# Tile FFN: tokens as the loaded operand of the down products, candidates with the grid entry outside

**Profiler page.** How to read it: one execution, slowest core, us unless ns; L and a number is a source line. 1 busy time by engine, 2 the same in 40 slices (tenths; PEclk the granted TensorE clock), 3 DMA queues, 4 the chain that set the end, 5 groups by cost and what they waited for, 6 DMA issues and landing times. The chain is left out here.

```text
span 2437.3 us, 25758 instructions
## 1 busy us (share of the span) xinstructions
PE 1695.5 (70%) x6717; PEld 923.3 (38%) x6757; DVE 1703.3 (70%) x2945; ACT 744.2 (31%) x3414; POOL 1209.4 (50%) x1117
## 2 busy tenths in 40 slices
PE   6797898589233999929399954880089992168883
PEld 3343344444122555615144532330034441156661
DVE  8999953977872221243499999886879998747784
ACT  4138734421000111101177776761000001024441
POOL 0077777830076677713277776650045550255552
PEclk9899998599656999969799999995579996555555
DMA  4000000000052566420488888874079990176773
GB/s 147 0 2 2 2 2 1 2 5 1 20 188 88 183 213 209 130 87 27 162 279 289 275 274 264 252 221 62 0 246 311 308 310 24 35 258 236 261 273 106
DMA packets 139856, 350.59 MB, mean 144 GB/s; under 512 B 36015, under 2 KB 36271, under 8 KB 139338
## 3 DMA queue, kind: packets, MB, share of 16 engines
q0 software_dynamic: 69760, 178.12, 24.3%
q1 hardware_dynamic: 69978, 171.09, 20.1%
HBM read 290.84 MB, written 58.28 MB: 143 GB/s over the span
## 5 line engine op out<-in xcount | busy, mean ns | idle before, releaser
L600 POOL DMA_INDIRECT edge_low<-final_low,l_low_at x264 | 304.4, 1153 | 205.4 <-DVE l_low_at L889 125.2
L422 POOL DMA_INDIRECT edge_final<-final_low,final_at_i x264 | 267.7, 1014 | 265.6 <-PEq L262 138.6
L1495 POOL DMA_INDIRECT score_left<-gat_left,k_src_i x272 | 303.1, 1114 | 146.9 <-issue 64.8
L1615 ACT ACTIVATE score_spare<-score_prod 128x65 f32<-128x65 f32 x1088 | 262.7, 243 | 64.9 <-DVE score_prod L1659 64.6
L1598 PE MATMUL score_z<-gats_nxr,score_hot 128*128 x790 | 196.3, 388 | 110.7 <-DVE score_prod L1655 97.7
L1811 POOL DMA_INDIRECT agg_left<-gat_left,k_src_i x136 | 133.5, 981 | 237.8 <-ACTq L1794 138.0
L1844 PE MATMUL agg_acc<-agg_wx,agg_to 128*128 128x512 f32 x544 | 236.6, 598 | 0.0
L1615 ACT ACTIVATION_READ_ACCUMULATOR score_spare<-score_prod 128x1 f32 x1088 | 203.4, 187 | 0.0
L1655 DVE TENSOR_TENSOR score_prod<-score_left,score_z 128x1024 f32<-128x1024 f32 x136 | 165.4, 1216 | 42.4 <-issue 21.8
L1824 DVE TENSOR_TENSOR agg_wx<-agg_left,gat_alpha 128x1024 f32<-128x1024 f32 x136 | 165.7, 1219 | 6.8 <-DMA agg_left<-gat_left,k_src_i 6.8
L1659 DVE TENSOR_TENSOR score_prod<-score_prod,gats_att 128x1024 f32<-128x1024 f32 x136 | 165.5, 1217 | 0.0
(11 more groups left out here) (529 smaller groups left out, 3254.9 us busy)
## 6 DMA issues: line engine op xcount, KB each, us to landing
gat_kept<-score_left SPq DMA_DIRECT2D x68, 520.0 KB, 4.5
agg_left<-gat_kept SPq DMA_DIRECT2D x68, 520.0 KB, 4.4
moew_w<-in_L_ffn_W SPq DMA_DIRECT2D x16, 2048.0 KB
sig_w<-in_tile_table SPq DMA_DIRECT2D x8, 2048.0 KB, 16.7
score_row<-edge_local SPq DMA_DIRECT2D x34, 256.0 KB, 5.2
tile_out<-tile_y SPq DMA_DIRECT2D x24, 256.0 KB, 2.3
score_left<-gat_left,k_src_i POOLq DMA_INDIRECT x272, 4.7
edge_low<-final_low,l_low_at POOLq DMA_INDIRECT x264, 2.1
```

The lines of the kernel that those rows point to most:

```text
L422: pool.indirect_dma_start(out=self.table, out_offset=bass.IndirectOffsetOnAxis(ap=self.at_i[:, c:c + 1], axis=0), in_=self.low[:, c, :], i ...
L600: pool.indirect_dma_start(out=low_t, out_offset=bass.IndirectOffsetOnAxis(ap=low_at[:, c:c + 1], axis=0), in_=low[:, c, :], in_offset=None ...
L1495: pool.indirect_dma_start(out=left[:, n % RING, u, :], out_offset=None, in_=table, in_offset=bass.IndirectOffsetOnAxis(ap=k.src_i[:, LOT * ...
L1615: i = act.activation(spare[:, h, :], prod[:, n % PRODS, 1, h, :], ACT.Copy, accum_out=alpha[:, out(n, 1)][:, h:h + 1])
```

**Timings so far.**

| what | value |
|---|---|
| median of 3 runs | 2436.08 us (2432.24 to 2438.66) |
| profiled execution, own time | 2439.01 us |
| its span | 2437.3 us |
| PE, DVE, ACT, POOL busy over the span | 70%, 70%, 31%, 50% |
| first turn_in of the tile FFN, last bring | 2149.15 us, 2406.43 us |
| granted clock, stretch 2292.00 to 2295.80 (a down product) | 0.94 |
| granted clock, stretch 2301.50 to 2308.40 (the next down product) | 0.50 |
| stretch 2270 to 2310: PE, DVE, ACT, POOL busy of 40 us | 32.44, 31.27, 16.51, 23.06 us |
| the same stretch, DMA | share 0.78, 270 GB/s |

**Reference program.**

```python
h = jnp.einsum('nd,nhd->nh', xf, Wd[tidx])             # down, 512 -> 128
hn = jax.nn.sigmoid(h)
idx = jnp.clip((hn * GRID).astype(jnp.int32), 0, GRID - 1)
base = jnp.take_along_axis(spline_bases[tidx], idx[..., None], axis=-1)[..., 0]
slope = jnp.take_along_axis(spline_slopes[tidx], idx[..., None], axis=-1)[..., 0]
local_pos = hn * GRID - idx.astype(h.dtype)
hs = base + slope * local_pos
y = jnp.einsum('nh,ndh->nd', hs, Wu[tidx]) * scale[tidx][:, None]   # up, 128 -> 512
return x + y.reshape(B, S, D)
```

**Modification.** The down product takes a block of 32 turned tokens as the loaded operand (128x32) and streams the 128 columns of the weights; its result has tokens in rows, in a new bank. ScalarE copies it to SBUF, and TensorE transposes it into the bank that the sigmoid reads. The candidates lie as grid entry, base or slope, token, with the token innermost; every predicated copy, the fill and the spline sum index them so.

```diff
@@ -2240,10 +2240,11 @@
         w = m.sb("w", [P, R4, LB, ROW])
         x = m.sb("x", [P, R4, D])
         xt = m.sb("xt", [P, 2, KD, P])
+        hr = m.sb("hr", [P, 2, P])
         hn = m.sb("hn", [P, R4, P])
         over = m.sb("over", [P, 2, BITS, P])
         left = m.sb("left", [P, 2, P])
-        cand = room.rearrange("p c n -> p (c n)").rearrange("p (b t f g) -> p b t f g", b=2, t=P, f=2)
+        cand = room.rearrange("p c n -> p (c n)").rearrange("p (b g f t) -> p b g f t", b=2, t=P, f=2)
         spline = m.sb("spline", [P, 2, P])
         slope = m.sb("slope", [P, P])
         hs = m.sb("hs", [P, 2, P])
@@ -2251,12 +2252,17 @@
         tb = [m.ps(f"tb{i}", [P, D]) for i in range(2)]
         hb = [m.ps(f"hb{i}", [P, D]) for i in range(2)]
         yb = [m.ps(f"yb{i}", [P, D]) for i in range(2)]
+        rb = [m.ps(f"rb{i}", [P, D]) for i in range(2)]
+        rowed, copied = m.sem("rowed"), m.sem("copied")
         w_got = [m.sem(f"w_got{i}") for i in range(R4)]
         x_got = [m.sem(f"x_got{i}") for i in range(R4)]
         stored = [m.sem(f"stored{i}") for i in range(2)]
         turned, laid, hidden, squashed, filled, splined, scaled, summed, brought, steps = (m.sem(q) for q in (
             "turned", "laid", "hidden", "squashed", "filled", "splined", "scaled", "summed", "brought", "steps"))
         blk = lambda u: slice(u * BT, (u + 1) * BT)
+        HG = GRID // 2
+        side = lambda n, u, s: w[:, n % R4, u, W_BASE:W_BASE + 2 * GRID].rearrange("p (f g) -> p g f", f=2)[
+            :, s * HG:(s + 1) * HG, :].unsqueeze(3).broadcast_to([P, HG, 2, BT])
 
         with nc.Block() as block:
             @block.gpsimd
@@ -2296,11 +2302,18 @@
                     pe.wait_ge(w_got[n % R4], 16 * LB * (n // R4 + 1))
                     pe.wait_ge(laid, n + 1)
                     if n >= 2:
+                        pe.wait_ge(copied, n - 1)
+                    for u in range(LB):
+                        for c in range(KD):
+                            i = pe.matmul(rb[n % 2][blk(u), 0:P], xt[:, n % 2, c, blk(u)], w[:, n % R4, u, c * P:(c + 1) * P],
+                                          start=(c == 0), stop=(c == KD - 1), tile_position=(0, u * BT))
+                    i.then_inc(rowed, 1)
+
+                def upright(n):
+                    pe.wait_ge(copied, n + 1)
+                    if n >= 2:
                         pe.wait_ge(squashed, n - 1)
-                    for u in range(LB):
-                        i = accumulate(pe, hb[n % 2][:, blk(u)], [
-                            (w[:, n % R4, u, c * P:(c + 1) * P], xt[:, n % 2, c, blk(u)]) for c in range(KD)])
-                    i.then_inc(hidden, 1)
+                    pe.transpose(hb[n % 2][:, 0:P], hr[:, n % 2, :], k.ident[:, :]).then_inc(hidden, 1)
 
                 def up(n):
                     pe.wait_ge(scaled, n + 1)
@@ -2313,22 +2326,32 @@
                 turn_in(0)
                 turn_in(1)
                 down(0)
+                upright(0)
                 turn_in(2)
                 down(1)
+                upright(1)
                 for n in range(NL):
                     if n + 3 < NL:
                         turn_in(n + 3)
                     if n + 2 < NL:
                         down(n + 2)
                     up(n)
+                    if n + 2 < NL:
+                        upright(n + 2)
 
             @block.scalar
             def _(act):
                 def lay(n):
                     act.wait_ge(turned, n + 1)
                     if n >= 2:
+                        act.wait_ge(rowed, n - 1)
+                    act.activation(xt[:, n % 2, :, :].rearrange("p c t -> p (c t)"), tb[n % 2][:, :], ACT.Copy).then_inc(laid, 1)
+
+                def row(n):
+                    act.wait_ge(rowed, n + 1)
+                    if n >= 2:
                         act.wait_ge(hidden, n - 1)
-                    act.activation(xt[:, n % 2, :, :].rearrange("p c t -> p (c t)"), tb[n % 2][:, :], ACT.Copy).then_inc(laid, 1)
+                    act.activation(hr[:, n % 2, :], rb[n % 2][:, 0:P], ACT.Copy).then_inc(copied, 1)
 
                 def squash(n):
                     act.wait_ge(hidden, n + 1)
@@ -2340,7 +2363,7 @@
                     if n >= 2:
                         act.wait_ge(splined, n - 1)
                     for u in range(LB):
-                        i = act.activation(cand[:, n % 2, blk(u), :, :], lower(n, u), ACT.Copy)
+                        i = act.activation(cand[:, n % 2, :, :, blk(u)], side(n, u, 0), ACT.Copy)
                     i.then_inc(filled, 1)
 
                 def scale(n):
@@ -2357,29 +2380,28 @@
                     if n >= 2:
                         act.wait_ge(stored[n % 2], 16 * (n // 2))
                     act.activation(y[:, n % 2, :], yb[n % 2][:, :], ACT.Copy).then_inc(brought, 1)
-                lower = lambda n, u: w[:, n % R4, u, W_BASE:W_BASE + 2 * GRID].rearrange("p (f g) -> p f g", f=2)[
-                    :, :, 0:GRID // 2].unsqueeze(1).broadcast_to([P, BT, 2, GRID // 2])
                 lay(0)
                 lay(1)
+                row(0)
                 squash(0)
                 fill(0)
                 lay(2)
+                row(1)
                 squash(1)
                 fill(1)
                 for n in range(NL):
                     if n + 3 < NL:
                         lay(n + 3)
                     if n + 2 < NL:
-                        squash(n + 2)
+                        row(n + 2)
                     scale(n)
                     if n + 2 < NL:
+                        squash(n + 2)
                         fill(n + 2)
                     bring(n)
 
             @block.vector
             def _(dve):
-                upper = lambda n, u: w[:, n % R4, u, W_BASE:W_BASE + 2 * GRID].rearrange("p (f g) -> p f g", f=2)[
-                    :, :, GRID // 2:GRID].unsqueeze(1).broadcast_to([P, BT, 2, GRID // 2])
                 c = Chain(dve, steps)
                 have = {}
 
@@ -2395,7 +2417,7 @@
 
                 def mask(n, level, tok, width):
                     count = tok.stop - tok.start
-                    return over[:, n % 2, level, tok].bitcast(I32).unsqueeze(2).unsqueeze(3).broadcast_to([P, count, 2, width])
+                    return over[:, n % 2, level, tok].bitcast(I32).unsqueeze(1).unsqueeze(1).broadcast_to([P, width, 2, count])
                 for j in range(2 * BITS):
                     bit(0, j)
                 dve.wait_ge(steps, have[0, 2 * BITS - 1])
@@ -2404,29 +2426,29 @@
                     ahead = (lambda j: bit(n + 1, j)) if n + 1 < NL else (lambda j: None)
                     dve.wait_ge(filled, n + 1)
                     for u in range(LB):
-                        first = c.mark(dve.copy_predicated(cand[:, b, blk(u), :, :], mask(n, 0, blk(u), GRID // 2), upper(n, u)))
+                        first = c.mark(dve.copy_predicated(cand[:, b, :, :, blk(u)], mask(n, 0, blk(u), HG), side(n, u, 1)))
                         if u == LB - 1:
                             ahead(0)
                     dve.wait_ge(steps, first)
                     every = slice(0, P)
-                    second = c.mark(dve.copy_predicated(cand[:, b, :, :, 0:4], mask(n, 1, every, 4), cand[:, b, :, :, 4:8]))
+                    second = c.mark(dve.copy_predicated(cand[:, b, 0:4, :, :], mask(n, 1, every, 4), cand[:, b, 4:8, :, :]))
                     ahead(1)
                     ahead(2)
                     dve.wait_ge(steps, second)
-                    third = c.mark(dve.copy_predicated(cand[:, b, :, :, 0:2], mask(n, 2, every, 2), cand[:, b, :, :, 2:4]))
+                    third = c.mark(dve.copy_predicated(cand[:, b, 0:2, :, :], mask(n, 2, every, 2), cand[:, b, 2:4, :, :]))
                     ahead(3)
                     ahead(4)
                     dve.wait_ge(steps, third)
-                    fourth = c.mark(dve.copy_predicated(cand[:, b, :, :, 0:1], mask(n, 3, every, 1), cand[:, b, :, :, 1:2]))
+                    fourth = c.mark(dve.copy_predicated(cand[:, b, 0:1, :, :], mask(n, 3, every, 1), cand[:, b, 1:2, :, :]))
                     ahead(5)
                     ahead(6)
                     dve.wait_ge(steps, fourth)
-                    risen = c.mark(dve.scalar_tensor_tensor(slope[:, :], left[:, b, :], float(GRID), cand[:, b, :, 1, 0], ALU.mult, ALU.mult))
+                    risen = c.mark(dve.scalar_tensor_tensor(slope[:, :], left[:, b, :], float(GRID), cand[:, b, 0, 1, :], ALU.mult, ALU.mult))
                     ahead(7)
                     if n >= 2:
                         dve.wait_ge(scaled, n - 1)
                     dve.wait_ge(steps, risen)
-                    dve.tensor_tensor(spline[:, b, :], slope[:, :], cand[:, b, :, 0, 0], ALU.add).then_inc(splined, 1)
+                    dve.tensor_tensor(spline[:, b, :], slope[:, :], cand[:, b, 0, 0, :], ALU.add).then_inc(splined, 1)
 
             @block.sync
             def _(sp):
```

**Predicted.** TensorE's own round, 9.8 us a group against 10.25, was taken as the bound: 0.45 us saved over 24 groups, 11 us, plus about 5 us over the last groups, made -16 us: 2420 us, range 2390 to 2450.

**After the run.** Change in run time: -1.5%.

| | before | after |
|---|---|---|
| median, four runs each | 2437.28 us (2432.24 to 2438.66) | 2402.86 us (2397.82 to 2405.68) |
| ratio | | 0.9847, 95% interval 0.9828 to 0.9865 |
| profiled execution, its span | 2439.01, 2437.3 us | 2401.69, 2400.0 us |

The change takes 34.4 us off the time; 16 were forecast. One entry ahead has to be read with a correction: in the kernel before, the first turning of tokens (turn_in) starts at 2140.72 us; 2149.15 is the second.

A forecast was written before the change was run, and what follows sets the result against it.

The forecast's parts named there:

- The chain: Tile FFN, per two groups: fetch 10.3 us, down product 5.5, squash, scale and up product 3.2; 9.5 us a group.
- the size of the down product: New down product in the tile FFN: 32 records, overlap expected only where blocks meet, an estimated 5.5 us.
- full overlap: Down product's column tiles always four at a time: 1.9 us; DMA the bound, near 8 us a group, about 2385 us.
- TensorE's own round: TensorE per group: up 1.9, transpose 0.4, turning 0.7, down 5.5, copy and scale 1.3; 9.8 us.
- The fetch: Weight fetch by DMA ahead of the down product: about 10.3 us per two groups.
- The added copy and transpose: After the down product: copy replacing the squash ahead of scaling, 0.28 us; one transpose on TensorE, 0.3 to 0.4 us.
- VectorE: Passes over 512 and 256 elements fall to 0.65 and 0.35 us, 1.5 us a group, hidden in the steady state.
- about 5 us over the last groups: End of the tile FFN, where VectorE ends last: its shorter passes save about 5 us.
- The way to the other side: Column tiles run singly at half clock: down product 7.4 us, round 11.6 us, near 2464 us; slower by over 0.3%: 0.20.

**Why the prediction was half of what was measured.**

The forecast was 2420 us, 16 us less than before; 2402.86 us was measured, 34.4 us less. It lay inside the range of 2390 to 2450 us, at less than half of the size.

- **The main cause** is the new down product (tokens loaded, 128 columns of the weights streamed) with the higher clock of TensorE that came with it. Put in alone, with the old layout of the candidates, it took the kernel to 2410.44 us, 31.7 of the 37.3 us that the ratios give. In the chain of a pair the stretch from down product to up product fell from 8.24 to 5.05 us; what follows the down product in it is 1.21 us in both kernels. Doing every down product twice, 64 records instead of 32, gave 24 us back: 2428.08 us. It did not give back all. Those 64 records took 5.03 us on average, not the old 5.95, and the granted clock was 0.96 over one stretch of 40 us, but how much of the remaining 13 us is the clock was not tried.
- **How it divides** between cheaper records and clock was not tried by an experiment with the clock held. An estimate from one pair's rows: the down product on the chain went from 7.03 to 3.84 us and the up product from 1.93 to 1.07, about 4.0 us together. At the same half clock the records went from 7.04 to 4.50 us, which is 2.5 us; the clock would be the other 1.5.
- **The chain** was read rightly: in most pairs of groups an up product releases a fetch of weights, the fetch lands, the down product runs, then the scaling and the next up product. With 10.93, 5.05 and 1.37 us it makes 17.35 us a pair, 8.68 a group, against 8.78 measured over the steady part. Leaving out half of the fetch took 37 us from the changed kernel, so the fetch is on that chain.
- **The step that failed is the size of the down product**, put at "an estimated 5.5 us". It took 3.53 to 4.50 us behind a long wait for a fetch, 2.46 us in most of the groups between, 3.2 us on average. Two things are in it. At the half clock it took 4.50 us at most, so the blocks overlapped more than was allowed for, or a single record costs less than the 0.24 us assumed; which of the two is not shown. The price for full overlap, 1.9 us, was right: with the records interleaved the product took 1.94 us at that clock. And the whole sum was reckoned at the half clock, at which two of the 24 products ran from end to end.
- **The clock was left out of the sum.** Before, the granted clock was 0.55 over the stage, and the unchanged up product took 1.93 us in all 24 groups; after, it was 0.80, and the up product took 1.07 us in 19 of them. The forecast kept 1.9 us. From the up product to the next fetch it took 1.37 us a pair instead of 2.23, 0.43 us a group, an estimated 9 us over the 21 steady steps. The Trainium skill, "TensorE: Matmul & The Clock Gate", "What's actually happening", says that by default the array is throttled and that activity releases it. By that rule one would not expect an engine that is busy for less of the time to gain clock; here the busy share fell from 211 of 268 us to 128 of 228 and the clock rose, so in this case the busy time of the profile did not foretell it.
- **TensorE's own round** was put at 9.8 us a group, above the 9.5 of the weight chain, and the forecast saving of 0.45 us a group was taken from it. It was never the limit after the change: in most pairs the second up product came 7.1 us behind the first, and the steady round fell by 1.6 us a group.
- **The fetch took some back**: from issue to down product 10.93 us instead of 9.99, with the DMA busy for 0.81 of the stage instead of 0.69. The forecast held it at 10.3 us, counted from the end of the up product; counted so, it was 11.23 in that pair.
- **The added copy and transpose** were 0.28 us and 0.33 to 0.48 us, as forecast.
- **VectorE**: the copies over 512 and 256 elements were expected at 0.65 and 0.35 us and took 0.73 and 0.44. That their gain is hidden in the steady state held with the old down product: the layout alone changed nothing (2442.47 us, ratio 1.0007). Behind the short down product it looks to be worth about 5.6 us, which is not clear of noise: without it VectorE is busy 35.5 of 40 us and the scaling waits for the spline up to 2.4 us at a time, 28.9 us in all against 14.2. The "about 5 us over the last groups" were not there: 13.14 us before and 12.99 us after from the 22nd to the last up product.
- **The start** was left out: three down products one after another, 6.9 us each before and 3.46, 2.46 and 3.66 us after, less new waits of 2.5 us for the fetch at two of them: 5.8 us up to the first up product.
- **The way to the other side**, column tiles one at a time at 7.4 us, did not come: 4.50 us was the longest. (The forecast has 7.8 us for the same case elsewhere; both are far off.) Nor did the tiles overlap four at a time; that took the loops exchanged, so that neighbouring records lie in different tiles. The down product then took 1.94 us at the half clock and 1.08 at the full one, and the kernel 2391.34 us with a round of 8.47 us, near the 2385 us and 8 us that were forecast for full overlap with the DMA as the bound. The Trainium skill, "TensorEngine Tiling (Array Packing)", "When to Use Tiling", names this very swap for a streamed dimension of 32, with four column tiles. The trace agrees, with the addition that the factor depends on the order: 1.56 at the half clock with blocks one after another (7.04 to 4.50 us), 3.6 with them interleaved (7.04 to 1.94 us).

**What to carry to other kernels.**

Where few columns are streamed against a full load, make the small side the loaded operand, and let records that follow each other lie in different column tiles. Price a change of TensorE's work at both levels of its clock, and look at what the other products of the stage would gain from a higher one. An engine that is hidden today, as VectorE was at 8 us a group, can become a limit when the chain ahead of it shrinks, so a change that is worth nothing alone is worth trying again behind another.

**What the runs showed of the hardware.**

- The granted clock did not follow how long TensorE was busy. With records that load 128x128 and stream 32 columns, a stretch busy for 35.17 of 40 us (2190 to 2230, before) had 0.50 throughout. With records that load 128x32 and stream 128 columns, stretches busy for 22 to 25 of 40 us had 0.80 to 0.87: the clock rose within a down product (0.57 in the 4.0 us from 2252.70) and stayed at 1.00 in the next up product. It is not the kind of record alone: in 8 of 24 groups before, the old records ran in 3.8 to 4.1 us, in one at a clock of 0.94. With the new records interleaved, done in 0.43 of the time, it was 0.59 to 0.63 over 40 us; with 64 of them 0.87 to 0.96. Loaded and streamed sizes changed together, so which of them matters is not shown.
- The time of a predicated copy on candidates of f32 went with the length of its runs. With the grid inside, 1024 elements in runs of 4, 512 in runs of 2 and 256 in runs of 1 took 1268, 1277 and 1244 ns, 256 runs each; with tokens inside 1301, 727 and 438 ns. The walk over the mask was changed along with it and was not tried by itself. The Trainium skill, "SBUF — State Buffer", "Door 1: The DMA port swizzle", puts it as lines of 16 bytes: each new line pays, and two accesses to a line are enough for the full rate. The equal times of 256 runs agree with a price for each new line. The rate does not: it was 1.24 ns an element at runs of 4, 2.49 at runs of 2, where a line is met twice, and 4.86 at runs of 1.
- Sums and products over 128 elements of f32 that read the candidates with a step of 16 elements took 368 ns, and 284 or 285 ns with tokens side by side.
